# Attention row maxima turned by one matmul and laid into the shift row by a DMA

**Profile.** One profiled execution on the slowest core, in us unless ns is written; L12 is line 12 of the kernel. 1 busy time (PEld: TensorE's weight loads), 2 busy tenths in 40 slices (PEclk: granted clock), 3 DMA queues, 4 the chain that ended last, 5 costly groups with the idle time before them and its releaser, 6 DMA issues.

```text
span 643.3 us, 8884 instructions; the slowest of 8 cores (633.9 to 643.3 us)
## 1 busy us (share of the span) xinstructions
PE 608.0 (95%) x3251; PEld 516.1 (80%) x3251; DVE 443.1 (69%) x613; ACT 385.6 (60%) x598; POOL 144.3 (22%) x151
## 2 busy tenths in 40 slices
PE   2899999999999999999999999999989888899996
PEld 1688999888887787888878788887768687899985
DVE  2874223543358887888888888876776879776775
ACT  2353222222268998989899898898720245754761
POOL 4410000000030033113303201020554049234015
PEclk9999999999999999999999999999998898789999
DMA  8336999443269484484677357000450061032002
GB/s 220 129 96 217 269 290 258 147 164 124 105 172 251 72 185 111 85 190 98 119 163 174 84 114 180 18 18 18 101 183 1 0 194 40 15 100 88 2 0 99
DMA packets 73954, 78.70 MB, mean 122 GB/s; under 512 B 34548, under 2 KB 56852, under 8 KB 73784
## 3 DMA queue, kind: packets, MB, share of 16 engines
q1 hardware_dynamic: 72040, 72.71, 42.7%
q0 software_dynamic: 1872, 5.43, 3.2%
HBM read 51.83 MB, written 26.29 MB: 121 GB/s over the span
## 4 chain that ended last, share of the span: by engine, by line
PE 85%; DVE 7%; DMA 3%; issue 2%; ACT 1%; POOLq 0%; POOL 0%; SPq 0%; DVEq 0%; ACTq 0%
PE a_ps L544 15%; PE a_ps L547 8%; PE a_ps_m L190 7%; PE a_ps L230 7%; PE a_ps L664 7%; PE a_ps L231 7%; PE a_ps L665 7%; PE a_ps L666 7%; PE f_ps_b L1203 4%; PE f_ps_i L1222 4%; PE f_ps_f L1167 3%; PE f_ps_a L1185 3%; PE p_ps L1002 3%; DMA o_raw<-in_x 2%; PE a_ps_m L199 1%
## 5 line engine op out<-in xcount | busy, mean ns | idle before, releaser
L219 DVE TENSOR_REDUCE a_mx<-a_ps_m 128x1 fp32r<-128x1024 f32 x96 | 117.4, 1223 | 35.8 <-PE a_ps_m L190 35.8
L258 DVE TENSOR_TENSOR a_pl<-x,xt 128x1024 fp32r<-128x1024 f32 x96 | 117.3, 1222 | 13.3 <-ACT xt L249 13.2
L241 ACT ACTIVATE x<-a_ps 128x1024 f32<-128x1024 f32 x96 | 97.9, 1020 | 19.3 <-PE a_ps L231 17.1
L249 ACT ACTIVATE xt<-x 128x1024 fp32r<-128x1024 f32 x96 | 101.7, 1060 | 2.8
L544 PE MATMUL a_ps<-vd,xt 128*128 128x512 f32 x288 | 89.6, 393 | 0.4 <-POOL rb L351 0.3
L230 PE MATMUL a_ps<-a_q,a_k 128*128 128x512 f32 x192 | 76.0, 396 | 0.0
L664 PE MATMUL a_ps<-xt,vd 128*128 128x512 f32 x192 | 75.7, 394 | 0.2 <-ACT x L277 0.2
L231 PE MATMUL a_ps<-a_q,a_k 128*128 128x512 f32 x192 | 75.7, 394 | 0.0
L665 PE MATMUL a_ps<-a_pl,vd 128*128 128x512 f32 x192 | 75.5, 393 | 0.0
L666 PE MATMUL a_ps<-xt,vd 128*128 128x512 f32 x192 | 75.3, 392 | 0.0
L544 PEld LDWEIGHTS a_ps<-vd,xt 128*128 128x128 f32 x288 | 54.3, 190 | 12.1 <-issue 0.6
(11 more groups left out here) (171 smaller groups left out, 1089.9 us busy)
## 6 DMA issues: line engine op xcount, KB each, us to landing
qk_scr<-x SPq DMA_DIRECT2D x24, 512.0 KB, 3.0
a_q<-qk_scr SPq DMA_DIRECT2D x36, 256.0 KB, 6.6
a_k<-qk_scr SPq DMA_DIRECT2D x36, 256.0 KB, 7.4
wp<-in_L_conv_w_qkv SPq DMA_DIRECT2D x9, 768.0 KB, 7.6
v_scr<-x SPq DMA_DIRECT2D x24, 256.0 KB, 4.9
vd<-v_scr SPq DMA_DIRECT2D x12, 512.0 KB, 9.2
w_scr<-xt POOLq DMA_DIRECT2D x8, 509.2 KB, 6.9
o_raw<-in_x SPq DMA_DIRECT2D x6, 512.0 KB, 11.8
```

The source lines that it names most:

```text
L219: dve.reduce_max(att.mx[:, r, c:c + 1], att.ps_m[:, :], axis=AX.X).then_inc(att.max_read, 1)
L241: act.activation(att.prob[:, s % RP, :], att.ps_s[:, s % RS, :], ACT.Exp, scale=1 / math.sqrt(D)).then_inc(att.exp_done, 1)
L249: act.activation(att.ph[:, s % RP, :], att.prob[:, s % RP, :], ACT.Copy).then_inc(att.hi_done, 1)
L258: dve.tensor_tensor(att.pl[:, w, :], att.prob[:, w, :], f(att.ph[:, w, :]), ALU.subtract).then_inc(att.lo_done, 1)
```

**Starting point.**

| what | value |
|---|---|
| measured, median of 3 | 644.11 us (644.09 to 645.94) |
| profiled execution: its time, its span | 645.12 us, 643.3 us |
| spans of the 8 cores | 633.9 to 643.3 us |
| granted TensorE clock, mean of a core | 0.983 to 0.997 of full |
| TensorE busy | 608.0 us, 95% |
| VectorE, ScalarE, GpSimd busy | 443.1, 385.6, 144.3 us |
| chain that ended last | PE 85%, DVE 7%, DMA 3% |
| 1x1024 copy into q2, L210 | x12, 1.02 us each (median) |
| 128x128 weight load of scores, L230 | 188 ns (median) |
| w_proj load (2304 KB): issued, to landing | at 190.59 us, 15.7 us |
| turn of the second head; den_t load of the first | 197.3 us; 215.34 us |
| first scores of the third head | 223.60 us |

**Reference program.**

```python
# x: (8, 768, 32, 32) float32
# layer 0
x = x + attention(group_norm(x))     # 12 heads of 64, N = 1024 tokens:
#   attn = softmax(q @ k.T * 64 ** -0.5);  o = (attn @ v) @ w_proj + b_proj
# layer 1
x = x + filter(group_norm(x))        # rfft2, two complex block layers (8 blocks of 96) with a mask, irfft2
```

**Modification.** The eight matmuls that turn a head's maxima, each one column to 1x128, become one with all 8 columns, which gives 8 rows of 128. ScalarE copies these 8x128, negated, to a new tile `rows` (two slots), and SyncE issues a DMA that lays them into row 0 of q2 as 1x1024. Scores wait for that DMA; the next row maxima wait for ScalarE's copy only. LEAD goes from 12 to 13, and the turn from the end of step 3 to the end of step 2. The shift DMA of head 0 is issued in the qkv stage, that of head 1 at the start of attention ahead of w_proj's load, and that of head g+2 behind the den_t load of head g.

```diff
-LEAD = NT + 4
+LEAD = NT + 5
 def row_max_step(pe, att, s):
-        pe.wait_ge(att.shift_set, after(i, HB, r - 1))
+        pe.wait_ge(att.rows_set, after(i, HB, r - 1))
 def turn_max_step(pe, att, identr, g):
-    for c in range(NT):
-        mm = pe.matmul(att.ps_m[0:1, c * P:(c + 1) * P], att.mx[:, r, c:c + 1], identr[:, :], start=True, stop=True)
-    mm.then_inc(att.turned, 1)
-
-
-def shift_step(act, att, g):
+    pe.matmul(att.ps_m[0:NT, 0:P], att.mx[:, r, :], identr[:, :], start=True, stop=True).then_inc(att.turned, 1)
+
+
+def shift_rows(act, att, g):
     i, r = divmod(g, HB)
     act.wait_ge(att.turned, after(i, HB, r))
     if g == 0:
         act.wait_ge(att.consts_set, 3)
-    act.wait_ge(att.qk_loaded[r], 96 * (i + 1))
-    act.activation(att.q2[0:1, r, :], att.ps_m[0:1, :], ACT.Copy, scale=-1.0).then_inc(att.shift_set, 1)
+    if g >= 2:
+        act.wait_ge(att.shift_set[(g - 2) % HB], 16 * ((g - 2) // HB + 1))
+    act.activation(att.rows[:, g % 2, :], att.ps_m[0:NT, 0:P], ACT.Copy, scale=-1.0).then_inc(att.rows_set, 1)
+
+
+def shift_load(sp, att, g):
+    sp.wait_ge(att.rows_set, HB + g + 1)
+    sp.dma_start(f(att.q2[0:1, g % HB, :].rearrange("o (c p) -> o c p", c=NT)), att.rows[:, g % 2, :]).then_inc(att.shift_set[g % HB], 16)
 def scores_step(pe, att, s):
-        pe.wait_ge(att.shift_set, after(i, HB, r))
+        pe.wait_ge(att.shift_set[r], 16 * (i + 1))
 # qkv stage, SyncE
+                if s == TURN_AT + 1:
+                    shift_load(sp, att, 0)
 # qkv stage, ScalarE
-                    shift_step(act, att, 0)
+                    shift_rows(act, att, 0)
 # attention
-    TURN = 3
+    TURN = 2
 # attention, SyncE
             for q in att.stored:
                 sp.wait_ge(q, STORED)
+            shift_load(sp, att, 1)
             sp.dma_start(wp[:, :, :], w_proj.rearrange("(t p) n -> p t n", p=P)).then_inc(att.wp_loaded, 16)
...
                     sp.dma_start(den_t[:, g % 2, :], den_scr[g].rearrange("(p c) -> p c", p=P)).then_inc(den_loaded, 16)
+                    if g + 2 < HEADS:
+                        shift_load(sp, att, g + 2)
                     sp.wait_ge(rec_done, g + 1)
# attention, ScalarE
                 if c == TURN + 1 and g + 1 < HEADS:
-                    shift_step(act, att, g + 1)
+                    shift_rows(act, att, g + 1)
# attention, VectorE: the reciprocals and products stay in the steps where they were
-                if c == (TURN + 1 if g < HEADS - 1 else TURN - 1) and g >= 1:
+                if c == (4 if g < HEADS - 1 else 2) and g >= 1:
-                if c == TURN and g % 2 and g >= 3:
+                if c == 3 and g % 2 and g >= 3:
```

More of the change, by code:

```diff
@@ L416, in _ @@
         def _(act):
-            for q, n in ((att.shift_set, HB), (att.exp_done, ST), (att.hi_done, ST)):
+            for q, n in ((att.rows_set, HB), (att.exp_done, ST), (att.hi_done, ST)):
                 act.sem_inc(q, n)
@@ L606, in attend_stage @@
         qk_loaded, consts_set = att.qk_loaded, att.consts_set
-        max_mm, max_read, turned, shift_set = att.max_mm, att.max_read, att.turned, att.shift_set
+        max_mm, max_read, turned = att.max_mm, att.max_read, att.turned
         o_raw, rb, wp = mem.o_raw, mem.rb, mem.wp
@@ L1466, in build @@
         att.consts_set, att.wp_loaded, att.b_loaded = sem("a_consts_set"), sem("a_wp_loaded"), sem("b_loaded")
-        att.max_mm, att.max_read, att.turned, att.shift_set = sem("a_max_mm"), sem("a_max_read"), sem("a_turned"), sem("a_shift_set")
+        att.max_mm, att.max_read, att.turned, att.rows_set = sem("a_max_mm"), sem("a_max_read"), sem("a_turned"), sem("a_rows_set")
+        att.shift_set = [sem(f"a_shift_set{r}") for r in range(HB)]
         att.on_done, att.rec_done, att.rec_stored = sem("on_done"), sem("rec_done"), sem("rec_stored")
@@ L1498, in build @@
                     att.mx = at("a_mx", [P, HB, NT], F32R)
+                    att.rows = mem.x1[D:D + NT, 4, 0:2 * P].rearrange("p (r n) -> p r n", r=2)
                     att.o_raw = mem.o_raw
```

**Predicted.** TensorE was taken to bound the attention stage, busy for 95% of the span. From 644.1 us, less 4.2 saved on turning matmuls, plus 1.5 of DMA stalls, came 641.4; the forecast was 641.3 us, range 638.8 to 645.0.

**Outcome.** The edit hardly moved the run time (-0.43%).

| | before | changed kernel |
|---|---|---|
| median, slowest core | 644.82 us (20 runs) | 642.59 us (20 runs) |
| ratio to before | 1 | 0.9957, 95% interval 0.9945 to 0.9970 |
| profiled execution, its span | 645.12, 643.3 us | 642.91, 641.1 us |
| spans of the 8 cores | 633.9 to 643.3 us | 630.0 to 641.1 us |
| TensorE busy, matmuls | 608.0 us, 3251 | 605.2 us, 3167 |

The kernel is faster by 0.43%, 2.8 us of 644.8 (1.9 to 3.5 by the interval). The ratio is taken over the executions and not from the two medians, which lie 2.2 us apart, and it leaves out three of the 40 executions, in which one die ran at a lower clock.

What follows compares the result with a forecast made beforehand.

Steps and rivals of the forecast that it cites:

- Main cause: Attention stage: TensorE, busy for 95% of the span without gaps, sets the pace, so time removed per head leaves the end.
- Size of the saving: Turning matmuls of each head: 0.47 us becomes 0.12 us, saving about 0.35 us a head, 4.2 us over 12 heads.
- The short copy: ScalarE's copy after the turn, 1x1024 (1.02 us) to 8x128: nothing added, as no TensorE wait ended on it.
- Stalls on the shift row's DMA: Scores waiting for the DMA queued on SyncE behind den_t: 1.5 us of stalls in all, ordinarily none.
- the estimate of den_t near 220 us: Third head: w_proj's load goes out later, den_t moves from 215.34 towards 220, scores wanted at 223.6, so a stall is possible.
- the late den_t at 313.69: One head's den_t load on SyncE's queue: the shift row behind it lands near 316, about 1.3 us after scores want it.
- The lead, the step that failed: Row maxima ahead of the attention stage: the extra lead moves one row-maximum step forward and adds none, 0 us.
- strongest way to the other side: SyncE loads delay the shift row in most heads, about 0.8 us in ten beyond the saving: 648 us; slower 0.13.

**Why the prediction was right.**

The forecast was 2.8 us less (641.3 us), and 2.8 us less was measured (interval 1.9 to 3.5; 2.2 us by the medians, 642.59 against 644.82). The direction and the main cause were right. That the size met to a tenth is luck: the sum behind it put the lead at nothing, the saving 0.8 us too small and the DMA's stalls 1.5 us too large, and these errors cancelled in part; about 1 us more was lost outside attention, which the sum did not count.

**Main cause, right.** The prediction said that TensorE sets the pace of the attention stage and issues without gaps, so that time taken off it comes off the end. Turning a head's maxima with one matmul in place of eight shortened the distance between turns from 22.82 to 22.40 us. With only the first of the eight matmuls left in the kernel before, and nothing else of the change, the distance was 22.40 us and the kernel took 0.9932 of before; with the one matmul issued eight times in the changed kernel the distance was 22.82 us again, and the gain was gone (1.0050).

**Size of the saving, somewhat too small.** The prediction allowed 0.12 us for the remaining matmul, for a weight load that would no longer be hidden. It took 0.07 us, and the gap behind the next matmul, 0.28 us, was there before as well (0.29 us). So 0.42 us a head, 5.0 us in all, where 4.2 were counted. The Trainium skill, "TensorE: Matmul & The Clock Gate", section "Back-to-back issue gap", puts isolated 128-column matmuls some 56 ns apart and pairs of weight load and matmul some 81 ns apart. Here eight pairs, with weights of only one column, took 0.47 us, 59 ns each, which is near the lower figure and below that for pairs.

**The short copy, right to within 1 us.** It was given no value, as no wait of TensorE ended on the long copy in the kernel before. By the ratio it has none: the kernel with the long copy, one matmul, the lead of 13 and no DMA took 0.9960 of before, the changed one 0.9965 on the same chip. But once the turn is short, the first row maximum of the third head catches up with the long copy: it waited 0.7 us for it on every core there, and showed no wait in the changed kernel, and the mean span of the cores was 636.9 us against 636.2. A wait that is absent before a change can appear once the engine in front of it is faster.

**Stalls on the shift row's DMA, not met.** 1.5 us were counted, for a head in which den_t is loaded late and for the third head. Neither stalled a matmul in the changed kernel. In the third head the estimate of den_t near 220 us was met (219.89), the row's DMA went out at 220.31 and one weight load waited 0.2 us. In the kernel before, the late den_t at 313.69 stood on SyncE's queue behind one slow round trip of the reciprocals (3.6 us on that core) and the loads that it held up; in the changed kernel that trip took 1.4 us, and den_t was issued at 310.60. The mechanism itself is real: with the lead put back to 12 the DMA had one step in place of two, matmuls waited 4.9 us a core for it, and the kernel took 1.0030 of before. By the way that the prediction named, behind a late den_t, came 2.0 us of it; 1.6 us came in the second head, where the DMA took up to 4.4 us to release the scores, and 1.3 us in the last head, where the copy itself came late. The Trainium skill, "DMA: Bandwidth & Descriptors", section "Rules for kernel authors", advises to issue a DMA early and to wait for it late, so that its fixed cost overlaps with compute. These runs agree: about 1.9 us from issue to release in most heads, unseen with two steps of 2.8 us in front of it.

**The lead, the step that failed.** The prediction said that the extra lead moves one row-maximum step forward and adds nothing. It adds no work but takes slack. The turn of the second head now waits for VectorE (0.2 to 0.5 us), sums near the end wait 0.2 us more for ScalarE in the mean of the cores, and on one core a row maximum waits 1.0 us for q: of 5.1 us that should have left the stretch from the last projection matmul to the last sum, 3.9 us did. In the kernel before, the lead of 13 alone cost 4.1 us in the mean of the cores (1.0089 on the slowest), 1.6 us of it in waits of row maxima for q and k. With one turning matmul it cost less: without the lead of 13 that kernel was 3.8 us under before in the mean of the cores (640.1 to 636.3), and with it 2.6 us on another chip (639.5 to 636.9).

**Added up.** 4.2 saved less 1.5 of DMA stalls was forecast (the sum gives 641.4, the forecast says 641.3); 5.0 saved less about 1.2 of lost slack is what the traces show, 3.8 us. The measured 2.8 us (and 3.3 us in the mean span of the cores in another comparison on one chip, 639.5 to 636.2) lies under it. In the profiled executions the difference lies outside attention: the qkv stage ended 0.5 us later and the stages behind attention took 0.8 us longer in the mean of the cores, with cores of one execution up to 8 us apart, so no cause is shown. The prediction's strongest way to the other side, shift rows delayed in most heads, did not happen: with the lead of 12 the row's DMA stalled TensorE's matmuls in three to five of the twelve heads, and with the lead of 13 in none.

**What to carry to other kernels.**

Where an engine issues without gaps, price a change by the distance between two like events on it, over many periods: 0.42 us a head stood out to 0.03 us, while whole times scattered by 2 us. Several narrow matmuls that use the same moving operand can become one with wider weights, and a DMA may then undo the shape that this gives, if there is time for it. Such time is usually bought by starting something earlier, and this is paid for elsewhere: list what the earlier step waits for (the engine before it, its loads), and how late each of these comes in its worst period, not in its median one. And list what stands just short of a wait beside the engine that gets faster, as the long copy did here.

**What the runs showed of the hardware.**

**A load of instructions beside a short DMA.** The round trip of the reciprocals (a DMA of 4 KB to DRAM, then the next issue, which waits on its semaphore) took 1.4 us in nearly all heads. In the kernel before it took 3.0 to 3.6 us in one head, the same on all eight cores. In the kernel with the lead alone (core 0) the slow one, from 296.98 to 300.09 us, has a load of the instruction queue in it, by the view of DMA from 298 to 300 us (queue, packets, MB, share of 16 engines):

```profile
q8 instruction: 1, 0.02, 3.0%
```

The traces of the kernel before, of the changed one and of the six experiments, read on two cores each, agree. Of 192 round trips 17 took 2.9 to 3.6 us, and in each of them such a load fell; in the other 175, at 1.4 to 1.5 us, none did. In the changed kernel no load met a trip, and all trips of these two cores were short. With its turning matmul issued eight times, the slow trip was back in the same head as before (293.56 to 296.68 us on core 0); with its lead put back to 12, other heads were hit (252.57 and 365.97 us). So both the number of matmuls and the lead decide which head is hit, and in the changed kernel it is none, which nobody had arranged. No run moved the instruction load alone, so that it causes the slow trip is strongly suggested and not shown.

**One queue, one delay.** With the lead of 12 in the changed kernel, a DMA of 4 KB that was ready at 270.48 us was issued 2.0 us later, as SyncE stood at the DMA ahead of it in its program, which waited for a semaphore until 272.06. From its issue to the release of the scores it took 1.86 us. In the second head the same DMA went out 0.1 us after its row was ready and took 3.3 to 4.4 us on five of the eight cores, against 1.8 to 1.9 us on the other three. The load of w_proj, 2304 KB, was issued right behind it on all eight. A load of the instruction queue fell in it on the five and not on the three, which fits what the round trips show and is again a coincidence in time.
